# Token norm moved into the attention beats of a convolution, attention and expert kernel, its weights loaded during sampling

## The chip, the core and the metric

The kernel runs on one core of one Trainium2 chip. The metric is the time of one execution on the device in microseconds (us); before the change the median of three runs is 1440.01 us. The engines are TensorE (PE in the profile, its weight loads PEld), VectorE (DVE), ScalarE (ACT), GpSimd (POOL) and SyncE (SP, which here only issues transfers). Each works through its own queue in order, and semaphores order the engines among each other.

## What is computed

A layer of a hybrid network on 8 images of 128 channels and 32 x 32 pixels: a deformable convolution, attention over a local window with a feed-forward step, and a mixture of eight experts of which each token takes two.

```python
x = x + _L0_conv_ref(_gn(x), ...)            # group norm, sampled convolution
t = _to_tokens(x)                            # 8 images of 1024 tokens, 128 wide
t = t + _L1_attn_ref(_ln_t(t), ...)          # the part of this document
t = t + _L1_ffn_ref(_ln_t(t), ...)           # router, top 2 of 8 experts
x = _from_tokens(t, x)

def _ln_t(v, eps=1e-05):                     # the token norm
    m = jnp.mean(v, axis=-1, keepdims=True)
    s = jnp.var(v, axis=-1, keepdims=True)
    return (v - m) / jnp.sqrt(s + eps)

def _L1_attn_ref(x, ...):                    # 8 heads, window of 32 before to 32 after
    q, k, v = x @ Wq + bq, x @ Wk + bk, x @ Wv + bv
    res = softmax(q k / sqrt(32) + rel_bias) v @ Wo + bo
    xs = _layer_norm(x + res, ln1_g, ln1_b)
    res = relu(xs @ W_lin + b_lin)
    return _layer_norm(xs + res, ln2_g, ln2_b)
```

## The kernel before

The activations lie in `X`, 128 channels on the partitions and 8192 tokens in the free dimension. A *half* is 512 tokens (half an image); there are sixteen. The program goes in stages, each a block in which every engine has its own list of instructions: `front` (group norm, convolution weights), `sample_fast` (sampling; a general version beside it is jumped over with these inputs), `token_norm`, `middle` (attention, the two norms around the linear layer, the router), `experts`, `combine`.

`token_norm` loads what attention needs (SP: constants, weights, and the table `a_bias` of relative positions, which is spread out by way of a scratch tensor `toeplitz`, copied twice by POOL and masked), and norms the sixteen halves: TensorE multiplies a half by `center` (subtracts the mean, into `n_pc`), ACT squares it, TensorE multiplies by `ones` (the variance, into `n_pv`), ACT takes logarithm (`Ln`) and exponential (`Exp`, scale -0.5) for the reciprocal root, and DVE multiplies into `XA`. It has four buffers of each kind in PSUM.

`middle` begins with small products that fold biases (into the bank set `p_s`, tile `a_ps`), and with the first seven projections, `due(-1)`: Q, Q, K, K and V of half 0 and K, K of half 1. All go through the one bank `p_m` (`a_pm`), and each waits until the one before it was copied out (Q by ACT into `a_Q`, K and V by DVE). Then come 78 *beats*, written out by hand; beats 0 to 63 attend to 128 tokens each, so four beats make a half. In beat `t` TensorE does: the scores of beat t+1 (64 small products into the four banks of `a_ps`), a transpose of an output, the first projection due, eight transposes of the exponentials, `layers(t)`, the other projections due, and the mix (`a_po`) of beat t-1. DVE adds the bias to the scores (`a_E`), finds the maxima (`a_nm`) and copies; ACT takes exponentials in two lots of four heads.

`layers(t)` has in turn, for an earlier half, four steps, which use bank 0 of `a_ps` once DVE has read the scores out of it: V1 (variance of the first norm, beats 7, 11, ...), LIN (the linear layer, beats 8, 12, ...), C2 (centring of the second norm) and V2 (its variance). For LIN, POOL multiplies the half by the root into `xs` (`l_xs`); a beat after V2 it multiplies into `z` (`l_z`), and DVE adds that to `X`. POOL also scales router rows and sends them with indirect transfers, in beats of their own. The scores of beat t+2 wait (`emptied`) until `a_ps` was read by what `layers(t)` started.

## Time and profile before

| what | us |
|---|---|
| median of three runs | 1440.01 |
| the three runs | 1435.0, 1441.76, 1440.01 |
| profiled execution, first to last instruction | 1434.1 |
| end of sampling in it (last DVE step) | 542.4 |
| first product and last result of the norm stage | 546.69, 597.2 |
| first of the seven projections | 599.65 |
| first scores | 620.93 |

The profile gives one execution; its times count from the first instruction. The rows below the change are of four kinds. A row of the timeline has start, duration, engine, line, operation, the tile written and the tiles read, and in brackets how long the engine had been idle and who released it. A row of a stretch has the busy time of each engine and the mean granted clock of TensorE (1.00 is 2.4 GHz, 0.50 is 1.2 GHz). A row of the waits has who waited for whom, the sum, how often and the longest.

### The profile page before, as it was taken

To read this page: it belongs to the slowest core of one execution; us is meant where nothing else is said; L and a number is where in the kernel's file an instruction comes from. 1 tells how busy PE (TensorE), PEld (TensorE's weight loads), DVE (VectorE), ACT (ScalarE), POOL (GpSimd) and SP (SyncE) were. 2 spreads that over 40 slices of the span, in tenths; PEclk is the share of its full clock that TensorE was granted. 3 is DMA by queue.
4 is the path that set the end of the run, shared out by engine and by line. 5 is a ranking of instruction groups with operands and counts; after the bars stand their busy time and mean duration, and the time that the engine had idled before them with its cause. 6 is when DMAs were issued, how large, how long until landed. Compare 5 with 4: busy or idle time off the path is not lost. (4 is left out here: it accounts for less than half of the span.)

```text
span 1434.1 us, 41383 instructions
## 1 busy us (share of the span) xinstructions
PE 1171.0 (82%) x13398; PEld 770.8 (54%) x13399; DVE 970.0 (68%) x2351; ACT 760.7 (53%) x1971; POOL 691.8 (48%) x820
## 2 busy tenths in 40 slices
PE   3983499989898996679897887887672999999964
PEld 1552244444444442246565555555451999999963
DVE  4996889898988861257676777778765444444435
ACT  1221555555554424537875766766542677777750
POOL 3000287877787891000105555555766455555540
PEclk9996599999999998879999999999865899999985
DMA  3000000000000003021112122122211222222228
GB/s 129 0 0 12 0 1 1 0 0 0 0 0 0 0 1 118 15 48 33 43 39 52 40 61 55 45 60 60 93 38 54 56 69 67 67 67 67 67 71 327
DMA packets 67555, 66.63 MB, mean 46 GB/s; under 512 B 13135, under 2 KB 57167, under 8 KB 67175
## 3 DMA queue, kind: packets, MB, share of 16 engines
q1 hardware_dynamic: 56679, 43.14, 11.1%
q0 software_dynamic: 8448, 17.58, 3.7%
q10 hardware_dynamic: 2304, 4.20, 0.8%
q8 instruction: 85, 1.39, 0.4%
q14 instruction: 39, 0.32, 0.1%
HBM read 29.93 MB, written 23.00 MB: 37 GB/s over the span
## 5 line engine op out<-in xcount | busy, mean ns | idle before, releaser
L1637 ACT ACTIVATE a_E<-a_E,a_nm 128x96 f32<-128x96 f32 x512 | 148.4, 363 | 99.9 <-DVE a_nm L1803 99.9
L2176 ACT ACTIVATE e_hT<-e_ph,e_b 128x128 f32<-128x128 f32 x544 | 155.4, 369 | 75.6 <-PE e_ph L2133 69.9
L441 POOL TENSOR_TENSOR s_pc<-s_wide,VP 128x512 f32<-128x512 f32 x112 | 143.1, 1278 | 74.8 <-ACT s_wide L520 68.9
L674 PE MATMUL s_pbc<-s_AT,s_sel 120*128 120x512 bf16 x400 | 134.5, 386 | 33.0 <-ACT s_wide L520 17.5
L432 POOL TENSOR_TENSOR s_acc<-s_acc,s_pb 128x512 f32<-128x512 f32 x112 | 142.3, 1270 | 22.1 <-DVE s_pb L603 21.7
L2144 PE MATMUL e_py<-e_shared,e_hT 128*128 x1088 | 150.8, 282 | 1.3 <-ACT e_hT L2176 0.8
L685 PE MATMUL s_pout<-s_pa,s_opT 128*128 128x512 f32 x288 | 149.6, 600 | 0.0
L2133 PE MATMUL e_ph<-e_xT,e_w1s 128*128 128x128 f32 x1088 | 148.0, 280 | 0.4 <-DVE e_w1s L2205 0.4
L1409 POOL DMA_INDIRECT slots<-m_pay,m_pos x128 | 127.0, 992 | 39.4 <-issue 38.3
L2114 POOL DMA_INDIRECT picks<-e_yw,e_rows x136 | 134.6, 990 | 22.6 <-POOL e_tick L2112 21.0
L2144 PEld LDWEIGHTS e_py<-e_shared,e_hT 128*128 128x128 f32 x1088 | 132.6, 192 | 5.6 <-issue 2.8
L2133 PEld LDWEIGHTS e_ph<-e_xT,e_w1s 128*128 128x128 f32 x1088 | 134.5, 195 | 1.8 <-issue 0.9
L520 ACT ACTIVATE s_wide<-s_pbc 128x512 f32<-128x512 f32 x112 | 66.4, 593 | 114.4 <-PE s_pbc L674 114.4
L603 DVE TENSOR_TENSOR s_pb<-s_pbc,VP 128x512 f32<-128x512 f32 x144 | 98.3, 682 | 27.8 <-PE s_pbc L674 27.8
L690 PE MATMUL s_pout<-s_pc,s_opT 128*128 128x512 f32 x224 | 115.3, 596 | 0.0
L674 PEld LDWEIGHTS s_pbc<-s_AT,s_sel 120*128 120x128 bf16 x400 | 38.4, 98 | 132.4 <-issue 56.6
L603 DVE TENSOR_TENSOR s_pa<-s_pbc,VP 128x512 f32<-128x512 f32 x144 | 98.5, 684 | 12.1 <-PE s_pbc L674 11.5
L2205 DVE COPY e_w1s<-e_w 128x512 f32 x136 | 58.7, 432 | 69.3 <-issue 69.3
L2211 DVE TENSOR_TENSOR e_yb<-e_py,e_b 128x128 f32<-128x128 f32 x136 | 39.7, 292 | 75.3 <-PE e_py L2144 75.3
L1499 PE MATMUL a_ps<-e_shared,a_Q 32*32 32x96 f32 x4096 | 68.9, 257 | 26.4 <-issue 9.5
L1797 DVE SCALAR_TENSOR_TENSOR a_E<-a_ps,a_bias 128x768 f32<-128x768 f32 x64 | 61.1, 955 | 33.5 <-PE a_ps L1499 33.2
L1427 POOL TENSOR_TENSOR l_z<-l_c2g,l_sq 128x512 f32<-128x512 f32 x13 | 16.5, 1267 | 120.1 <-ACT l_sq L1702 120.1
(241 smaller groups left out, 2395.4 us busy)
## 6 DMA issues: line engine op xcount, KB each, us to landing
a_V<-a_VT SPq DMA_DIRECT2D x176, 68.0 KB
e_rows<-slots SPq DMA_DIRECT2D x136, 66.0 KB, 1.8
c_y<-picks SPq DMA_DIRECT2D x16, 512.0 KB, 5.6
X<-in_x SPq DMA_DIRECT2D x8, 512.0 KB, 8.2
out<-c_o ACTq DMA_DIRECT2D x16, 256.0 KB, 5.3
picks<-e_yw,e_rows POOLq DMA_INDIRECT x136, 2.3
e_w<-in_w SPq DMA_DIRECT2D x1, 2048.0 KB, 7.5
slots<-m_pay,m_pos POOLq DMA_INDIRECT x128
```

The lines of the kernel that those rows point to most:

```text
L432: nc.gpsimd.tensor_tensor(acc[j][:], before, prod_b[b % 3][:], ALU.add)\
L441: nc.gpsimd.tensor_tensor(prod_c[k][:].rearrange("p (a b) -> p a b", a=HALF), wide[k][:].rearrange("p (a b) -> p a b", a=HALF), window(n, ...
L603: dve.tensor_tensor(out[:].rearrange("p (a b) -> p a b", a=HALF), p_bc[bank_of["spread", t]][:].rearrange("p (a b) -> p a b", a=HALF), win ...
L674: pe.matmul(p_bc[bank_of["spread", t]][:], sel[:, t % 5, :], AT[j][:, t // 5, :], start=True, stop=True).then_inc(bc, 1)
L685: pe.matmul(p_out[j][:], opT[:], prod_a[a % 3][:], start=(a == 0), stop=False)\
L690: pe.matmul(p_out[j][:], opT[:], prod_c[(j * NC + i) % 2][:], start=False, stop=False)\
L1409: nc.gpsimd.indirect_dma_start(out=slots, out_offset=bass.IndirectOffsetOnAxis(ap=pos[:, c, a + k:a + k + 1].bitcast(U32), axis=0), in_=pa ...
L1637: act.activation(E[t % 2][:, o, :], E[t % 2][:, o, :], ACT.Exp, bias=nm[:, t % 2, o:o + 1]).then_inc(powered, 1)
L2114: nc.gpsimd.indirect_dma_start(out=picks, out_offset=bass.IndirectOffsetOnAxis(ap=rows[j][:, P:P + 1].bitcast(U32), axis=0), in_=yw[j][:], ...
L2133: last = pe.matmul(p_h[j % 2][:, q * P:(q + 1) * P], w1s[j % 2][:, q, :], xT[j % 2][:], start=True, stop=True)
L2144: last = pe.matmul(p_y[j % 2][:, 0:P], hT[j % 2][:, q, :], w2[:, bass.ds(e, 1), q * P:(q + 1) * P].rearrange("p o h -> p (o h)"), start=(q ...
L2176: ins = act.activation(hT[j % 2][:, q, :], p_h[j % 2][:, q * P:(q + 1) * P], ACT.Gelu, bias=b1[:, bass.ds(e, 1), q:q + 1].rearrange("p o h ...
```

## The change

`token_norm` is gone as a stage. Its loads stand in `sample_fast`, on SP behind that stage's own, and so do the table's memset, copies and masks on POOL, ahead of POOL's sampling work. What only the router and the experts need is loaded at the start of `middle`. The first three halves are normed at the start of `middle`, and the seven projections write into six banks that nothing else uses yet. The other thirteen halves are normed inside the beats, three halves ahead: half h = t/4 + 3 is centred in beat t = 0, 4, ... 48 (`centred_at`), copied out by ACT and squared by POOL; its variance is taken two beats later (`spread_at`), and POOL multiplies a beat after that.

```diff
+    def centred_at(t):
+        h = t // US + FIRST
+        return h if t % US == 0 and h < NS else None
+    def spread_at(t):
+        h = t // US + FIRST
+        return h if t % US == 2 and h < NS else None
...
+        first_c = (wide(0), wide(1), wide(0))
+        first_v = (p_o[:], p_m[:], wide(1))
+        first_bank = dict(zip(due(-1), (p_o[:], p_s[:, 1], p_s[:, 2], p_s[:, 3], p_m[:], p_s[:, 0], p_o[:])))
...
                 for t in range(BEATS):
+                    h = spread_at(t - 1)
+                    if h is not None:
+                        pool.wait_ge(n_rooted, h + 1)
+                        nc.gpsimd.tensor_tensor(tokens(h), tokens(h), nsq[:], ALU.mult).then_inc(n_normed, 1)
+                    h = centred_at(t)
+                    if h is not None:
+                        pool.wait_ge(n_copied, h - FIRST + 1)
+                        pool.wait_ge(n_normed, h)
+                        nc.gpsimd.tensor_tensor(nsq[:], tokens(h), tokens(h), ALU.mult).then_inc(n_squared, 1)
                     h = at(t, LIN)
                     if h is not None and h < LATE:
                         pool.wait_ge(inverted1, h * 2 + 2)
...
                 def product(x):
...
-                    if n:
+                    if n >= len(due(-1)):
...
                 def emptied(t):
...
+                    h = centred_at(t)
+                    if h is not None:
+                        pe.wait_ge(n_copied, h - FIRST + 1)
+                    h = spread_at(t)
+                    if h is not None:
+                        pe.wait_ge(n_logged, h + 1)
...
+                    h = centred_at(t)
+                    if h is not None:
+                        pe.matmul(p_s[:, 1], center[:], raw(h), start=True, stop=True).then_inc(n_centered, 1)
                     h = at(t, V1)
...
+                    h = spread_at(t)
+                    if h is not None:
+                        pe.wait_ge(n_squared, h + 1)
+                        pe.matmul(p_s[:, 2], ones[:], nsq[:], start=True, stop=True).then_inc(n_varied, 1)
...
                 def layers(t):
+                    h = centred_at(t)
+                    if h is not None:
+                        act.wait_ge(n_centered, h + 1)
+                        act.activation(tokens(h), p_s[:, 1], ACT.Copy).then_inc(n_copied, 1)
...
+                    h = spread_at(t)
+                    if h is not None:
+                        act.wait_ge(n_varied, h + 1)
+                        act.activation(nsq[:], p_s[:, 2], ACT.Ln, bias=eps[:]).then_inc(n_logged, 1)
...
                 def roots(t):
...
+                    h = spread_at(t)
+                    if h is not None:
+                        act.wait_ge(n_logged, h + 1)
+                        act.activation(nsq[:], nsq[:], ACT.Exp, scale=-0.5).then_inc(n_rooted, 1)
```

TensorE at the start of `middle`, before: `a_pm` is the one bank of the projections, `a_Q`'s and the K and V copies are waited for as `a_act_took` and `a_dve_took`.

```order
L1582 MATMUL a_ps<-l_vec,l_lin 128x1 [waits m_mid_in,a_cleared,a_loaded]
L1583 MATMUL a_ps<-m_wr,k_center 128x8
L1584 MATMUL a_ps<-k_ident,a_wo 128x128
L1585 MATMUL a_ps<-l_vec,k_center 128x1
L1586 MATMUL a_ps<-a_bo,k_center 128x1
L1452 MATMUL a_pm<-XA,a_wq 128x512
L1589 MATMUL a_ps<-k_center,l_woT 128x128 [waits l_bias_out]
L1452 MATMUL a_pm<-XA,a_wq 128x512 [waits a_act_took]
L1452 MATMUL a_pm<-XA,a_wk 128x512 [waits a_act_took]
L1452 MATMUL a_pm<-XA,a_wk 128x512 [waits a_dve_took]
```

The same place after: the squares of the first halves lie in `l_xs`, `l_y` and `l_z`.

```order
L1565 MATMUL a_po<-l_xs,k_ones 128x512 [waits n_squared]
L1565 MATMUL a_pm<-l_y,k_ones 128x512 [waits n_squared]
L1580 MATMUL a_ps<-k_center,l_woT 128x128 [waits l_bias_out]
L1559 MATMUL a_pt<-X,k_center 128x512 [waits n_normed]
L1414 MATMUL a_po<-XA,a_wq 128x512 [waits n_logged,n_normed,l_bias_out,a_cleared]
L1414 MATMUL a_ps<-XA,a_wq 128x512 [waits n_normed]
L1414 MATMUL a_ps<-XA,a_wk 128x512 [waits n_normed] x2
L1565 MATMUL a_pt<-l_z,k_ones 128x512 [waits n_normed,n_squared]
L1417 MATMUL a_pm<-a_wv,XA 128x128 [waits n_normed,n_logged]
L1417 MATMUL a_pm<-a_wv,XA 128x128 x3
L1414 MATMUL a_ps<-XA,a_wk 128x512 [waits n_normed]
L1414 MATMUL a_po<-XA,a_wk 128x512 [waits n_normed,a_act_took]
```

The projections no longer wait for the copy of the one before, and norm products of the first three halves stand among them.

TensorE in beat 8, the first with a LIN product, before, from the first projection to the next scores (`a_pt` are the transposes, `a_po` the mix).

```order
L1452 MATMUL a_pm<-XA,a_wq 128x512 [waits a_dve_took]
L1512 MATMUL a_pt<-k_ident,a_E 96x128 [waits a_pt_dve,a_powered]
L1512 MATMUL a_pt<-k_ident,a_E 96x128 [waits a_powered] x3
L1512 MATMUL a_pt<-k_ident,a_E 96x128 [waits a_pt_act,a_powered]
L1512 MATMUL a_pt<-k_ident,a_E 96x128 [waits a_powered] x3
L1554 MATMUL a_ps<-l_xs,l_ling 128x512 [waits l_scaled1,a_biased]
L1452 MATMUL a_pm<-XA,a_wk 128x512 [waits a_act_took]
L1530 MATMUL a_po<-a_V,a_PT 32x17 [waits a_ostored,a_scaled,a_windowed1,a_pt_act,a_pt_dve]
L1530 MATMUL a_po<-a_V,a_PT 32x17 x31
L1499 MATMUL a_ps<-e_shared,a_Q 32x96 [waits l_clipped,a_biased]
```

And after.

```order
L1414 MATMUL a_pm<-XA,a_wq 128x512 [waits n_normed,a_dve_took]
L1480 MATMUL a_pt<-k_ident,a_E 96x128 [waits a_pt_dve,a_powered]
L1480 MATMUL a_pt<-k_ident,a_E 96x128 [waits a_powered] x3
L1480 MATMUL a_pt<-k_ident,a_E 96x128 [waits a_pt_act,a_powered]
L1480 MATMUL a_pt<-k_ident,a_E 96x128 [waits a_powered] x3
L1517 MATMUL a_ps<-X,k_center 128x512 [waits a_biased]
L1525 MATMUL a_ps<-l_xs,l_ling 128x512 [waits l_scaled1]
L1414 MATMUL a_pm<-XA,a_wk 128x512 [waits n_normed,a_act_took]
L1498 MATMUL a_po<-a_V,a_PT 32x17 [waits a_ostored,a_scaled,a_windowed1,a_pt_act,a_pt_dve]
L1498 MATMUL a_po<-a_V,a_PT 32x17 x31
L1467 MATMUL a_ps<-e_shared,a_Q 32x96 [waits n_copied,l_clipped,a_biased]
```

The centring stands between the transposes and LIN, and the next scores also wait for its copy.

POOL in the beats around the first sends of router rows, before.

```order
L1409 DMA slots<-m_pay,m_pos 67584x132 x8
L1427 TENSOR_TENSOR l_z<-l_c2g,l_sq 128x512 [waits l_finished,l_kept2,l_inverted2]
L1409 DMA slots<-m_pay,m_pos 67584x132 x4
L1420 TENSOR_TENSOR l_xs<-XA,l_sq 128x512 [waits l_added,l_inverted1]
L1409 DMA slots<-m_pay,m_pos 67584x132 x4
```

And after.

```order
L1359 DMA slots<-m_pay,m_pos 67584x132 x8
L1368 TENSOR_TENSOR XA<-XA,n_nsq 128x512 [waits n_rooted]
L1386 TENSOR_TENSOR l_z<-l_c2g,l_sq 128x512 [waits l_finished,l_kept2,l_inverted2]
L1359 DMA slots<-m_pay,m_pos 67584x132 x4
L1373 TENSOR_TENSOR n_nsq<-XA 128x512 [waits n_normed,n_copied]
L1379 TENSOR_TENSOR l_xs<-XA,l_sq 128x512 [waits l_added,l_inverted1]
L1359 DMA slots<-m_pay,m_pos 67584x132 x4
```

The square, which waits for the copy of the centring (`n_copied`), stands ahead of `xs`, and the multiplication that ends a half stands ahead of `z`.

## Rows read from the trace of the kernel before

**Rows 1.** Timeline, all engines: the end of sampling to the first scores.
```profile
541.73 0.69 DVE L610 TENSOR_TENSOR X<-X,s_pout 128x512 f32<-128x512 f32 x1 [3.22 <-PE s_pout L695]
...
546.69 2.08 PE L1060 MATMUL n_pc<-X,k_center 128*128 128x512 f32 x2 [5.01 <-DMA k_ident<-in_c_ident]
...
596.54 0.69 DVE L1092 TENSOR_TENSOR XA<-n_pc,n_sq 128x512 f32 x1 [0.60 <-ACT n_sq L1082]
...
599.65 2.05 PE L1452 MATMUL a_pm<-XA,a_wq 128*128 128x512 f32 x2
...
608.41 0.75 DVE L1777 TENSOR_SCALAR e_shared<-a_pm,a_bk 128x512 f32<-128x512 f32 x1 [5.95 <-PE a_pm L1452]
...
609.21 2.08 PE L1452 MATMUL a_pm<-XA,a_wk 128*128 128x512 f32 x2 [0.92 <-DVE e_shared L1777]
...
620.93 1.30 PE L1499 MATMUL a_ps<-e_shared,a_Q 32*32 32x96 f32 x64 [0.94 <-DVE e_shared L1777]
```

**Rows 2.** Timeline, all engines: one turn of the norm stage, two halves overlapping.
```profile
563.23 0.60 ACT L1075 ACTIVATE n_sq<-n_pc 128x512 f32<-128x512 f32 x1 [0.91 <-DVE XA L1092]
563.72 0.68 ACT L1080 ACTIVATE n_sq<-n_pv,k_eps 128x512 f32<-128x512 f32 x1
...
564.44 0.63 ACT L1082 ACTIVATE n_sq<-n_sq 128x512 f32<-128x512 f32 x1
564.84 1.02 PE L1060 MATMUL n_pc<-X,k_center 128*128 x2
...
565.21 0.69 DVE L1092 TENSOR_TENSOR XA<-n_pc,n_sq 128x512 f32 x1 [2.03 <-ACT n_sq L1082]
...
565.98 0.60 ACT L1075 ACTIVATE n_sq<-n_pc 128x512 f32<-128x512 f32 x1 [0.91 <-DVE XA L1092]
```

**Rows 3.** Timeline: a LIN beat, from the transposes to the next scores.
```profile
689.46 1.04 PE L1512 MATMUL a_pt<-k_ident,a_E 128*96 128x128 f32 x8
...
689.54 1.27 POOL L1420 TENSOR_TENSOR l_xs<-XA,l_sq 128x512 f32<-128x512 f32 x1 [4.28 <-ACT l_sq L1698]
...
690.52 1.17 ACT L1637 ACTIVATE a_E<-a_E,a_nm 128x96 f32<-128x96 f32 x4 [0.17 <-DVE a_nm L1803]
...
690.96 1.10 PE L1554 MATMUL a_ps<-l_xs,l_ling 128*128 128x512 f32 x2 [0.47 <-POOL l_xs L1420]
...
692.09 0.69 ACT L1672 ACTIVATE l_y<-a_ps,l_blin 128x512 f32<-128x512 f32 x1 [0.41 <-PE a_ps L1554]
...
693.52 0.95 PE L1499 MATMUL a_ps<-e_shared,a_Q 32*32 32x96 f32 x64
```

**Rows 4.** TensorE's waits from 660 to 1000 us: sum, times, longest.
```profile
PE a_ps L1566 <- DVE a_E L1797: 12.8, 5, 2.9
PE a_ps L1550 <- DVE a_E L1797: 9.8, 5, 2.3
...
PE a_ps L1554 <- POOL l_xs L1420: 4.9, 12, 0.5
```

**Rows 5.** Timeline: POOL's first product in sampling; the copies of the bias table.
```profile
165.63 1.09 POOL L441 TENSOR_TENSOR s_pc<-s_wide,VP 128x512 f32<-128x512 f32 x1 [33.62 <-ACT s_wide L520]
...
562.19 1.59 POOL L1042 COPY a_bias<-a_bias 128x768 f32<-128x768 f32 x2 [17.08 <-DMA a_bias<-toeplitz]
```

**Rows 6.** Stretches of ten us: busy time of each engine, granted clock, transfers.
```profile
610.00:620.00 10.00, 7.52 (x14) 2.79 (x12) 2.19 (x3) 0.00 (x0) 0.00 (x0) 0.50 0.17 39
...
770.00:780.00 10.00, 6.92 (x144) 4.77 (x145) 5.63 (x17) 4.10 (x12) 6.55 (x7) 0.83 0.20 56
```

**Rows 7.** Timeline: a V2 beat and what follows it.
```profile
679.86 1.02 PE L1570 MATMUL a_ps<-l_sq,k_ones 128*128 128x512 f32 x2
...
683.99 1.27 POOL L1427 TENSOR_TENSOR l_z<-l_c2g,l_sq 128x512 f32<-128x512 f32 x1 [15.48 <-ACT l_sq L1702]
...
685.54 0.74 DVE L1847 SCALAR_TENSOR_TENSOR X<-l_z,l_vec,X 128x512 f32<-128x512 f32 x1
```

**Rows 8.** Timeline, TensorE: the first pair after an idle stretch inside the beats.
```profile
772.86 1.79 PE L1566 MATMUL a_ps<-l_y,k_center 128*128 128x512 f32 x2 [2.89 <-DVE a_E L1797]
```

More of the change, by code:

```diff
@@ L411, in _ @@
                              d["c_select"].rearrange("r b c -> r (b c)")).then_inc(w_in, 16)
+                sp.wait_ge(att.masked, 1)
+                flat = [[8 * QW + 1, QB], [2 * QW, 4], [1, 2 * REACH + 1]]
+                sp.dma_start(att.toeplitz.rearrange("i r h w -> i (r h w)"),
+                             att.bias[1][0:QB].rearrange("p r h w -> p (r h w)")).then_inc(att.rel_in, 16)
+                sp.wait_ge(att.rel_in, 16)
+                for hh in range(2):
+                    dst = bass.AP(att.toeplitz.tensor, hh * QW, flat)
+                    src = bass.AP(d["rel_bias"].tensor, hh * 4 * (2 * REACH + 1),
+                                  [[0, QB], [2 * REACH + 1, 4], [1, 2 * REACH + 1]])
+                    sp.dma_start(dst, src).then_inc(att.rel_in, 16)
@@ new lines, in _ @@
+                sp.wait_ge(att.rel_in, 48)
+                for c in range(UB):
+                    sp.dma_start(att.bias[1][c * QB:(c + 1) * QB].rearrange("p r h w -> p (r h w)"),
+                                 att.toeplitz.rearrange("i r h w -> i (r h w)")).then_inc(att.rel_in, 16)
+                for dst, src in ((const.center, "c_center"), (const.ones, "c_ones"), (const.ident, "c_ident")):
+                    sp.dma_start(dst[:], d[src]).then_inc(const.loaded, 16)
+                for dst, src in ((att.wq, "wq"), (att.wk, "wk"), (att.wv, "wv"), (att.wo, "wo"), (att.bq, "bq"),
+                                 (att.bk, "bk"), (att.bo, "bo")):
+                    sp.dma_start(dst[:], d[src]).then_inc(att.loaded, 16)
@@ L413, in _ @@
+                sp.dma_start(att.bv[:], d["bv"].partition_broadcast(P)).then_inc(att.loaded, 16)
+                for dst, src in ((lay.lin, "w_lin"), (lay.vec, "mid_vec"), (lay.wr, "wr")):
+                    sp.dma_start(dst[:], d[src]).then_inc(lay.loaded, 16)
             @block.gpsimd
             def _(pool):
+                nc.gpsimd.memset(att.bias[1][0:QB], NEG).then_inc(att.masked, 1)
                 nc.gpsimd.memset(zero[:], 0.0).then_inc(zeroed, 1)
+                nc.gpsimd.memset(const.eps[:], EPS).then_inc(att.masked, 1)
@@ L417, in chunk @@
+                pool.wait_ge(att.rel_in, 16 * (3 + UB))
+                for v in (0, 2):
+                    nc.gpsimd.tensor_copy(att.bias[v][:], att.bias[1][:]).then_inc(att.masked, 1)
+                pool.wait_ge(att.masked, 4)
+                nc.gpsimd.memset(att.bias[0][0:QB, :, :, 0:REACH], NEG).then_inc(att.masked, 1)
+                nc.gpsimd.memset(att.bias[2][(UB - 1) * QB:, :, :, QW - REACH:], NEG).then_inc(att.masked, 1)
+                pool.wait_ge(att.masked, 6)
                 def chunk(c, j, n):
@@ L904, in _ @@
                 pe.nop()
-def skewed(eng, steps, lags, body, period, first):
-    for s in range(first):
-        body(s, s % period, s // 2)
-    with eng.Fori(first // period, steps // period) as i:
-        for k in range(period):
-            body(i * period + k, k, i * (period // 2) + k // 2)
-    for s in range(steps, steps + lags):
-        body(s, s % period, s // 2)
-def within(c):
-    return not isinstance(c, int) or 0 <= c < NCH
-def some(c, n):
-    return not isinstance(c, int) or c >= n
 class AttnWeights:
@@ L1225, in middle @@
         z = sb(nc, st, "l_z", [P, CH])
+        nsq = sb(nc, st, "n_nsq", [P, CH])
+        first_sq = (xs, y, z)
         RT = RING * TPC
@@ L1630, in take @@
                     act.wait_ge(made, number[x] + 1)
-                    act.activation(Q[s % 2][:, m, :], p_m[:], ACT.Identity, bias=bq[:, m:m + 1])\
+                    act.activation(Q[s % 2][:, m, :], bank(x), ACT.Identity, bias=bq[:, m:m + 1])\
                        .then_inc(act_took, 1)
@@ L1725, in _ @@
                         take(x)
+                first_root(2)
+                act.wait_ge(bias_out, 8)
                 exps(0, 0, HEADS)
@@ L1960, in place @@
                     dve.tensor_copy(pos[:, :, ks], fpos[:, :, 0:n]).then_inc(labelled, 1)
-                for x in due(-1):
-                    if not by_act(x):
-                        take(x)
-                dve.wait_ge(aw.masked, 5)
+                first_normed(0)
+                first_normed(1)
+                for x in due(-1)[2:4]:
+                    take(x)
+                first_normed(2)
+                for x in due(-1)[4:]:
+                    take(x)
+                dve.wait_ge(aw.masked, 6)
                 soft(0)
```

244 lines of the change are left out of this document (110 added, 134 removed).

## The prediction

> **What bounds the kernel now.** I read the timeline first, at the seam between sampling and attention [rows 1]. Sampling's last step ends at 542.4 (541.73 + 0.69). Then come a norm stage of sixteen halves, first product at 546.69, last result at 597.2, and seven projections through one PSUM bank, first at 599.65. The first scores start at 620.93. So 78.5 us pass in which no engine is full: in the norm stage a half takes 2.75 us while its own work is 0.60 + 0.68 + 0.63 on ACT, twice 1.02 on TensorE and 0.69 on DVE [rows 2]; in the projections TensorE waits for each copy (0.75 on DVE) before it writes the one bank again. That is what the change can take away.
>
> Then the attention beats, 64 of them. The timeline of one LIN beat [rows 3] shows TensorE without a gap from the transposes (689.46) to the next scores (693.52) but for 0.47 us, where it waited for POOL's `xs`. Its list of waits over the stretch 660 to 1000 [rows 4] says the same: 12 waits for `xs` make 4.9 us, 5 + 5 waits for DVE's `a_E` make 22.6. TensorE's queue is therefore the path in most beats, and what is put into its queue, or what it is made to wait for, counts nearly in full. What is put on ACT and POOL counts only where TensorE waits for it.
>
> **The opening: a gain of 54.5.** The loads go into sampling. There POOL sits idle 33.62 us before its first product, and its present wait for the bias table, from the memset to the copies, is 17.08 [rows 5]; 17 fits under 34, so I price them at 0.5, between 0 and 1. What stands there afterwards is one TensorE queue of thirteen 512-column products (three centrings, three variances, seven projections) with the small bias products between. ACT's and DVE's steps of one half run under the products of the next, except twice: the first normalised half is waited for (about 0.9), and after the last product come 1.3 us until its copy is out. The level of TensorE's clock is the open size: after the idle seam a pair took 2.08, at full clock 1.02 [rows 1, 2]; the low level lasted through the present projections (granted 0.50 in 610 to 620, [rows 6]), where TensorE waits 0.92 us for a copy before a pair of 2.08 [rows 1]. The new queue has hardly any such waits, so I take the low level for the first four products and full clock for nine: 544.1 + 4 x 2.07 + 1.9 (small bias products) + 0.9 + 9 x 1.04 + 1.3 = 565.9; with two small waits for semaphores 566.4. That is 54.5 before 620.93. Bounds: all thirteen low, 45 gained; all at full clock, 59.
>
> **The beats: what is added.** Thirteen halves are now normed inside them: two products on TensorE, three ACTIVATEs, and two POOL multiplications of 1.27 each (the length of `xs`, [rows 3]). Where they stand in the queues decides.
>
> *The LIN beat, eleven times.* In beats 8, 12, ... 48 the centring of one half and the LIN product of another fall together. Both orders above show it: on TensorE the centring stands ahead of LIN, and on POOL the square `n_nsq` stands ahead of `xs`. LIN needs `xs`; `xs` stands behind the square; the square needs ACT's copy of the centring; and ACT makes that copy only after the first four exponentials of the beat. So TensorE, having made the centring, waits for a round through two engines. On the beat of [rows 3]: transposes end at 690.5, centring to 691.6, exponentials end at 691.69, copy 0.60 to 692.3 (as the square from PSUM in [rows 2]), square 1.27, `xs` 1.27, each with 0.07 to 0.15 of semaphore: LIN starts at 695.05 instead of 690.96. Behind it on TensorE stand the K projection, the mix and the next scores, and behind those DVE's softmax and ACT's second exponentials, so that the whole beat moves by 4.1. The wait of 0.47 for `xs` is inside this. Nothing covers it: DVE's routing in the same beat comes after the mix in its queue. 11 x 4.1 = 45. From below: if only the new product counted, 11 x 1.0 = 11; from above, where the exponentials start later, 4.4 each, 48.
>
> *The centring in beats 0 and 4*, without LIN: one product, 2 x 1.0 = 2, between 0 and 2.4.
>
> *The variance, thirteen times*, in the V2 beat: one product more on TensorE, 1.0 as V2's 1.02 [rows 7]. ACT makes a second logarithm (0.68) and a second root (0.63), POOL the multiplication that ends the half, ahead of `z` (683.99 to 685.26 now). `z` then ends about 2.6 later (0.68 + 0.63 + 1.27); DVE's closing step at 685.54, which started 0.3 after `z` ended, waits, and the division that TensorE needs for the next beat stands behind it. I count 1.3 a time, between 0.95 (the product alone, in the four V1 beats where DVE is late anyway) and 1.9: 13 x 1.3 = 17, from 12 to 25.
>
> *The clock.* Each LIN beat now holds an idle stretch of about 3.5 us on TensorE. The trace has a like one: after 2.89 us idle the next pair took 1.79 [rows 8], and in those ten us the mean granted clock was 0.83, which is a third of them, 3.4 us, at 1.2 GHz [rows 6]. That costs up to 1.7 a time. I take 0.8, as not every wait will do it and in four of the eleven beats TensorE waits for DVE right afterwards: 11 x 0.8 = 9, from 0 to 19.
>
> The Trainium skill has a rule against such a loop, in "TensorE: Matmul & The Clock Gate", section "HAM oscillation — how this bites in real kernels": a wait that comes in every round throttles TensorE in every round, so each round begins cold. By the rule this term would be 19, the sum 10 higher; the row above agrees for one wait of 2.89, and no run here shows it for a wait in every round.
>
> **The sum**, against the profiled execution (span 1434.1, which is 5.9 under the median of 1440.0): -54.5 + 0.5 + 45 + 2 + 17 + 9 = +19, so 1453, and on the median **1459**.
>
> **Rivals.**
> - *The clock falls in all eleven LIN beats*, 1.7 each: 19 instead of 9, so 1469. For it: the idle stretch would be longer than the 2.89 that did it. Against: half of the loss falls where TensorE waits for DVE anyway.
> - *The opening stays at the low level*: 9.5 less gained, 1468. For it: today it did for the whole of the projections; against: today's queue has gaps.
> - *About no change.* The longer beat eats the waits that TensorE has in other beats: of the 22.6 us for `a_E` [rows 4] about half goes, 11, and no clock loss follows: 1459 - 11 - 9 = 1439. For it: these waits are of DVE's routing, and DVE idles in the LIN wait. Against: the routing stands behind the mix and so moves along.
> - *Faster.* The LIN beat pays only its product, 1.2 instead of 4.1, without clock loss: 1459 - 32 - 9 = 1418. The place is LIN's wait for `xs`; the point from which it decides is 2.4 us a beat (4.1 - 19 / 11), below which the change gains. It would need `xs` to be there when the centring ends, so POOL would have to be through with the square within 1 us; its 1.27 and ACT's 0.60 speak against it. That leaves the chance that I have a queue wrong.
> - *It doesn't do what it says*: the bias table comes too late and POOL holds up sampling. It would have to take 34 us instead of 17; I give it nothing of its own.
>
> **How the numbers follow.** 1459 has a chance of 0.50; the clock 0.12, the low opening 0.08, no change 0.17, faster 0.13. Slower by over 0.5% (7 us, about what a measurement of this kernel can tell from no change) is 0.50 + 0.12 + 0.08 = 0.70, within it 0.17, faster 0.13. The range goes from 1424, which takes in no change and the near side of faster (its own 1418 stays out), to 1482, where the clock and the low opening come together: 1459 + 10 + 9.5 = 1478, and a little for the variance term. The forecast's own bounds are 1446 to 1472.
>
> **What would show it.** In the changed kernel's trace: first scores at 566, a few us either way; eleven waits of the LIN product for `l_xs`, near 3.4 us each, in the list of waits; the copy of the centring right after the first exponentials; stretches of granted clock below 1 after LIN beats; a logarithm and a root of `n_nsq` between V2 and V1. I am wrong if LIN's waits sum to less than 15 us, if the beats from first to last scores are longer by less than 50 us, or if the first scores start after 580.

## The result: 9 us slower, where 19 had been forecast

The changed kernel takes 1447.78 us (median of 8 runs, 1441.98 to 1454.19), the kernel before 1439.64 (8 runs, 1435.0 to 1443.89). The ratio is 1.0063, with a 95% interval from 1.0046 to 1.0080: slower by 6.6 to 11.5 us. The direction was forecast and the time lies in the range, but the size was not: 19 was forecast, 9.1 came. The experiments below split the 9.1 into the terms of the sum. Only one of them, the opening, is off by more than its interval, and it is off by 9.

### The profile after

The page of the changed kernel, engines and the granted clock in 40 slices of 36 us:

```profile
PE 1172.5 (81%) x13398; PEld 777.6 (54%) x13399; DVE 962.4 (67%) x2338; ACT 756.8 (52%) x1970; POOL 722.2 (50%) x844
PEclk9996699999999999989999988999855899999985
```

TensorE has as many instructions as before. The stages ahead of and behind attention have slices with a clock well under 1; attention (slices 16 to 29) has none below 8. What happens in single beats is too short for a slice and has to be read from the timeline.

The seam, TensorE (start, length, operation; in brackets the idle time ahead of it and what ended it). It answers to [rows 1]:

```profile
543.66 3.39 PE L1559 MATMUL a_pt<-X,k_center 128*128 128x512 f32 x4 [2.21 <-PEq L803]
546.84 0.42 PE L1572 MATMUL a_ps<-l_vec,l_lin 128*128 128x1 f32 x2
...
548.01 1.10 PE L1565 MATMUL a_po<-l_xs,k_ones 128*128 128x512 f32 x2
548.95 1.02 PE L1565 MATMUL a_pm<-l_y,k_ones 128*128 128x512 f32 x2
...
551.35 1.12 PE L1559 MATMUL a_pt<-X,k_center 128*128 128x512 f32 x2 [1.16 <-DVE XA L1792]
552.32 1.02 PE L1414 MATMUL a_po<-XA,a_wq 128*128 128x512 f32 x2
553.17 1.02 PE L1414 MATMUL a_ps<-XA,a_wq 128*128 128x512 f32 x2
...
561.05 0.95 PE L1467 MATMUL a_ps<-e_shared,a_Q 32*32 32x96 f32 x64 [1.67 <-DVE e_shared L1816]
```

The first scores start at 561.05 instead of 620.93. Two centrings run at a mixed clock (3.39 for both; at full clock it would be about 2, at the low level about 4), and all products of 512 columns behind them at full clock. A product's row is 1.02 long, but the next one starts 0.85 after it (552.32 to 553.17).

A LIN beat, all engines, from the transposes to the next scores. It answers to [rows 3]:

```profile
637.18 1.04 PE L1480 MATMUL a_pt<-k_ident,a_E 128*96 128x128 f32 x8
638.00 1.17 ACT L1652 ACTIVATE a_E<-a_E,a_nm 128x96 f32<-128x96 f32 x4
638.05 1.02 PE L1517 MATMUL a_ps<-X,k_center 128*128 128x512 f32 x2
639.11 0.60 ACT L1681 ACTIVATE XA<-a_ps 128x512 f32<-128x512 f32 x1
639.79 1.04 POOL L1373 TENSOR_TENSOR n_nsq<-XA 128x512 f32<-128x512 f32 x1 [5.52 <-ACT XA L1681]
640.78 1.26 POOL L1379 TENSOR_TENSOR l_xs<-XA,l_sq 128x512 f32<-128x512 f32 x1
642.10 1.20 PE L1525 MATMUL a_ps<-l_xs,l_ling 128*128 128x512 f32 x2 [3.02 <-POOL l_xs L1379]
643.09 1.91 PE L1414 MATMUL a_pm<-XA,a_wk 128*128 128x512 f32 x2
```

The round of the prediction can be followed row by row: centring on TensorE, copy on ACT, square on POOL, only then `xs`, then LIN, with 3.02 us of waiting on TensorE. The square took 1.04, not the 1.27 that was assumed from `xs`. Behind the wait the K projection took 1.91 instead of 1.02: the clock has fallen.

TensorE's waits from 555 to 1035 us (sum, times, longest), against [rows 4]:

```profile
PE a_ps L1525 <- POOL l_xs L1379: 37.8, 12, 3.4
PE a_ps L1537 <- DVE a_E L1836: 13.9, 5, 2.9
PE a_ps L1521 <- DVE a_E L1836: 12.2, 5, 2.6
```

The waits for `xs` went from 4.9 to 37.8; those for `a_E` did not shrink (22.6 before, 26.1 now).

Each LIN beat as a stretch of its own, from its scores to the next ones (length; busy time and instructions of TensorE, its loads, DVE, ACT, POOL; granted clock; transfers). Four of the changed kernel:

```profile
606.12:617.83 11.71, 8.50 (x145) 4.39 (x145) 3.25 (x4) 6.65 (x19) 2.26 (x2) 0.76 0.01 3
635.03:645.92 10.89, 7.70 (x145) 4.04 (x145) 4.21 (x8) 6.63 (x19) 2.26 (x2) 0.87 0.01 2
664.45:676.30 11.85, 8.55 (x146) 4.41 (x146) 4.32 (x9) 6.42 (x18) 2.26 (x2) 0.75 0.00 1
...
726.64:736.24 9.60, 6.39 (x146) 3.58 (x146) 4.24 (x10) 5.51 (x17) 5.18 (x9) 1.00 0.01 2
```

and the first two of them in the kernel before:

```profile
665.17:671.21 6.04, 5.66 (x144) 3.30 (x144) 3.07 (x4) 5.36 (x17) 1.27 (x1) 1.00 0.08 18
...
687.55:693.52 5.97, 5.50 (x144) 3.30 (x144) 3.10 (x5) 5.36 (x17) 1.27 (x1) 1.00 0.06 14
```

With hardly more instructions the beat takes 10.7 to 12.0 us instead of 6, at a granted clock of 0.75 to 0.88 instead of 1.00. So it is in ten of the eleven; the fifth (the last row above) waited 3.2 us as well, kept its clock and took 9.60. Cut in this way, the eleven LIN beats sum to 123.8 us in the changed kernel and 64.8 in the one before: 5.4 longer each.

### The profile page after: what moved, and what is told of

Same layout as the page of the kernel before. It is cut to its first block and busy times, and to the rows that moved or that the text cites. A ratio compares the mean times of both kernels' runs of the same rounds, so it can differ in the third digit from the quotient of the medians.

```text
span 1446.9 us, 41344 instructions
## 1 busy us (share of the span) xinstructions
PE 1172.5 (81%) x13398; PEld 777.6 (54%) x13399; DVE 962.4 (67%) x2338; ACT 756.8 (52%) x1970; POOL 722.2 (50%) x844
## 5 line engine op out<-in xcount | busy, mean ns | idle before, releaser
L2221 ACT ACTIVATE e_hT<-e_ph,e_b 128x128 f32<-128x128 f32 x544 | 155.4, 369 | 77.2 <-PE e_ph L2178 75.5
L636 DVE TENSOR_TENSOR s_pa<-s_pbc,VP 128x512 f32<-128x512 f32 x144 | 98.5, 684 | 12.3 <-PE s_pbc L707 11.8
L1368 POOL TENSOR_TENSOR XA<-XA,n_nsq 128x512 f32<-128x512 f32 x13 | 16.5, 1270 | 149.8 <-ACT n_nsq L1729 149.8
```

What stands on the lines that cost most here:

```text
L636: dve.tensor_tensor(out[:].rearrange("p (a b) -> p a b", a=HALF), p_bc[bank_of["spread", t]][:].rearrange("p (a b) -> p a b", a=HALF), win ...
L2221: ins = act.activation(hT[j % 2][:, q, :], p_h[j % 2][:, q * P:(q + 1) * P], ACT.Gelu, bias=b1[:, bass.ds(e, 1), q:q + 1].rearrange("p o h ...
```

## The experiments

All ratios are to the kernel before, measured beside it on the same chip; microseconds are the difference of two ratios times 1440. An interval of a ratio is 2 to 5 us to either side, in one case 7.

### Two second profiles: how far does one execution repeat?

> The kernel before once more, for a second profile: where do its executions (1435.0 to 1443.9) differ? Theory: the seam and the beats repeat within 1 us (first scores 620.9, last scores 1022.3), and what differs lies behind the last scores, where TensorE waits for transfers. Rival: the beats themselves differ by 3 us or more from one execution to the next.

> The changed kernel once more, for a second profile, as was done for the kernel before: how far do the beats from the first to the last scores repeat? Theory (single executions differ by 5 in the beats and by 5 behind them): 465 to 475 for the beats against 469.8, and the eleven LIN beats within 3 of 123.8. Rival (the LIN beats' excess is itself of one execution): they differ by over 6.

The stretch from the first to the last scores in one row each, columns as above. The kernel before, first profile and second:

```profile
620.93:1022.26 401.33, 337.87 (x8994) 225.28 (x8995) 302.83 (x842) 276.29 (x795) 159.61 (x204) 0.97 0.20 49
```
```profile
618.98:1025.81 406.83, 347.29 (x8995) 233.79 (x8995) 302.54 (x841) 276.50 (x795) 160.83 (x205) 0.93 0.20 48
```

The changed kernel, first and second:

```profile
561.05:1030.85 469.80, 374.10 (x9046) 241.17 (x9047) 305.51 (x850) 297.06 (x834) 188.45 (x229) 0.92 0.17 43
```
```profile
560.17:1036.73 476.56, 380.31 (x9046) 246.11 (x9047) 306.68 (x849) 296.93 (x834) 187.94 (x229) 0.91 0.17 42
```

For the kernel before the rival is right: the beats of two executions differ by 5.5 us, with the same instructions, and TensorE's busy time differs by 9.4. The column that moved with it is the granted clock, 0.97 against 0.93: twice the missing share times the length is 24 us at the low level in one and 57 in the other. The seam did not repeat within 1 us either: the first scores differ by 2.0. In the changed kernel the beats differ by 6.8 (476.56 is just outside what was expected), the eleven LIN beats by only 1.2 (123.8 and 125.0). Behind the last scores there were 411.8 and 412.8 us before, 416.1 and 410.1 after: no difference beyond what repeats differ by. So the excess of the LIN beats belongs to the kernel, and a term of less than 5 us cannot be read from one pair of profiles. The means of the two profiles give -59.4 for the opening (first scores), +69.1 for the beats and +0.7 behind them.

### `xs` ahead of the square

```diff
                     h = at(t, LIN)
                     ...
                         nc.gpsimd.tensor_tensor(xs[:], tokens(h), sq1[:], ALU.mult).then_inc(scaled1, 1)
+                    h = centred_at(t)
+                    if h is not None:
+                        pool.wait_ge(n_copied, h - FIRST + 1)
+                        pool.wait_ge(n_normed, h)
+                        nc.gpsimd.tensor_tensor(nsq[:], tokens(h), tokens(h), ALU.mult).then_inc(n_squared, 1)
```

(and these lines taken away above it)

> The POOL order changed and nothing else: in the LIN beat xs stands ahead of the square of the centred half. Theory (order): TensorE's wait for xs in the eleven LIN beats, 37.8 us in all against 4.9 before, comes only from that order, and the low clock behind it comes from that wait. The eleven beats, 5.4 us longer each than before, then keep only their product, 1.1: 11 x 4.3 = 47 less, about 1401 us, waits of LIN for xs near 5 us again, granted clock 1.0 in those beats. Rival (the wait moves): ACT's copy of the centring, 0.60 between the two halves of the exponentials, holds up Relu and the second exponentials, so that the beat keeps 2 us or more of its excess: 1410 to 1425. A second rival: the square, now later, holds up the variance product two beats on: waits of the variance product for n_nsq, 1420 or more.

Measured: 1406.31 us, ratio 0.9773 (0.9740 to 0.9806), 42 us less than the changed kernel. The first LIN beat in the timeline:

```profile
608.99 1.28 POOL L1374 TENSOR_TENSOR l_xs<-XA,l_sq 128x512 f32<-128x512 f32 x1 [4.29 <-ACT l_sq L1721]
...
609.77 1.02 PE L1517 MATMUL a_ps<-X,k_center 128*128 128x512 f32 x2
...
610.64 1.02 PE L1525 MATMUL a_ps<-l_xs,l_ling 128*128 128x512 f32 x2
...
611.49 1.02 PE L1414 MATMUL a_pm<-XA,a_wk 128*128 128x512 f32 x2
```

Centring, LIN and the K projection stand 0.85 apart, at full clock, without a wait. The order on one queue was the cause. The 42 us are 5 less than the 47 expected, though the LIN beats fell by all of it and more, to 73.8: the other beats take 354.6 us, against 346.0 and 351.6 in the two profiles of the changed kernel. In four of the eleven `xs` is still late for LIN, by 0.3 to 1.4 us (and by 2.3 in beat 52, which has no centring): on POOL the norm's multiplication, `z` and the routing steps or sends stand ahead of it there.

### The waiting time filled with idle products

```diff
                         pe.matmul(p_s[:, 1], center[:], raw(h), start=True, stop=True).then_inc(n_centered, 1)
+                        if at(t, LIN) is not None:
+                            for _ in range(3):
+                                pe.matmul(p_s[:, 2], center[:], raw(h), start=True, stop=True)
```

> TensorE makes three products more (center by the raw half, into a bank that nobody reads) between the centring and LIN in the eleven LIN beats, where it now waits about 3.0 us; no other engine does anything else. It prices the clock alone. Theory (the granted clock falls because of that wait, and the beat's later products at the low level cost 1.3 us each time): clock 1.0 in those beats, LIN starts where it did, 11 x 1.3 = 14 less, about 1434 us. Rival (the low level costs nothing, since TensorE's later products lie beside the exponentials and the softmax): 1445 to 1450 with the clock at 1.0. Rival (the clock falls for another reason): clock still 0.7 to 0.85 in the LIN beats and 1448 or more.

Measured: 1438.35 us, ratio 1.0007 (0.9989 to 1.0026). The same LIN beat:

```profile
604.12:613.72 9.60, 8.96 (x152) 4.73 (x152) 3.06 (x4) 5.84 (x18) 2.26 (x2) 1.00 0.01 3
```

More work and a shorter beat: 9.60 instead of 11.71, at clock 1.00. LIN starts 7.0 after the scores, as in the changed kernel. All eleven now show 1.00 and sum to 106.5 instead of 123.8 and 125.0, so the low level cost 17.3 to 18.5 in them, 1.6 each. The whole kernel gained 8.1 by the ratio (4 to 12 with both intervals), about half. That is the size of the prediction's term, which had two reasons: that not every wait would lower the clock, and that part of the loss falls where TensorE waits for DVE anyway. The first did not hold, ten of eleven did; whether the second did, and where the other half was given back, is not shown. The profiles can't tell: the other beats take 350.8 us here, against 346.0 and 351.6 with the low clock.

### The variance, with and without the stall

Left out in both: the variance product, logarithm, root and final multiplication; with `xs` first the square, too.

```diff
-                        pe.matmul(p_s[:, 2], ones[:], nsq[:], start=True, stop=True).then_inc(n_varied, 1)
...
-                        act.activation(nsq[:], p_s[:, 2], ACT.Ln, bias=eps[:]).then_inc(n_logged, 1)
...
-                        act.activation(nsq[:], nsq[:], ACT.Exp, scale=-0.5).then_inc(n_rooted, 1)
...
-                        nc.gpsimd.tensor_tensor(tokens(h), tokens(h), nsq[:], ALU.mult).then_inc(n_normed, 1)
```

> On top of the kernel with xs first: the second half of the in-beat norm is left out (the square, the variance product, its logarithm and root, and the final multiplication, thirteen times each), so thirteen halves are only centred; what is computed differs in this. Centring and its copy stay. It prices what the prediction put at 17 (1.3 for each of thirteen), against the 1406 of xs first. Theory (product only): after the reorder TensorE's queue is the path in most beats, so the variance costs its product, 13 x 1.0 = 13: 1393. Rival (as predicted, with z's delay): 17 to 20 less, 1386 to 1389. Rival (hidden): by the beats of the changed kernel, where the V2 and V1 beats grew by only 4 to 8 in all, 5 less, 1401.

> The changed kernel (square ahead of xs, so LIN waits as it does there) without the variance product, its logarithm and root and the multiplication that ends a half, thirteen times each; what is computed differs in this. The square stays. With xs first the same part cost 20 us. Theory (the stall pays for it: in the four microseconds that LIN waits, ACT, DVE and POOL get ahead, so TensorE's waits in the next beats shrink by about what the variance adds): 3 to 8 less than the changed kernel's 1448, 1440 to 1445. Rival (the two add up, and the profiles mislead): 17 to 20 less, 1428 to 1431.

Measured with `xs` first: 1384.2 us, ratio 0.9636 (0.9609 to 0.9663), 19.7 us below the kernel with it. The 17 of the prediction, product and delay of `z` together, lies in the interval (14 to 26), the product alone (13) just outside. Where it lies is only in part where the prediction put it: by the two profiles the eleven V2 and V1 beats give back 11.0 us, and the eleven LIN beats another 6.3 (73.8 to 67.5), since without the multiplication and the square `xs` is no longer late. Measured with the stall: 1431.94 us, ratio 0.9966 (0.9942 to 0.9989), 14.0 below the changed kernel. Neither the 3 to 8 nor the 17 to 20 that were expected: the intervals leave open whether the stall hides some 6 us of the variance or none, and the square, which stays here, is a part of the difference too. What they exclude is that the stall pays for it, which the beats of one pair of profiles had suggested (V2 and V1 beats only 4 to 8 longer in all). That reading fell.

### The centring product

On top of the last kernel with `xs` first and no variance, ACT copies the raw half:

```diff
-                        pe.matmul(p_s[:, 1], center[:], raw(h), start=True, stop=True).then_inc(n_centered, 1)
...
-                        act.wait_ge(n_centered, h + 1)
-                        act.activation(tokens(h), p_s[:, 1], ACT.Copy).then_inc(n_copied, 1)
+                        act.activation(tokens(h), raw(h), ACT.Copy).then_inc(n_copied, 1)
```

> On top of the kernel without the variance: the centring product in the beats is left out too; ACT copies the raw half instead of the product's result, in the same place, so TensorE has nothing of the in-beat norm left, and what is computed differs in this as well. It splits the 52 us by which the kernel without the variance (ratio 0.9636) lies below the kernel before into the opening and the thirteen centring products, which the prediction put at -54 and at 13. Theory (in the LIN beat the product fills TensorE's old wait of 0.5 for xs, so it costs 0.3 to 0.4 there): 3 to 6 less than the 1384.2 of that kernel, about 1379 to 1381, and the opening alone is worth 57. Rival (as predicted, 1.0 each): 11 to 13 less, 1372. Rival (it is free): 1384.

Measured: 1376.6 us, ratio 0.9564 (0.9529 to 0.9599): 10.4 less, 0.8 a product, between the theory and the rival and nearer to the rival; but with both intervals it is 4 to 17, which takes in both. The two profiles speak for the theory where it was made: the eleven LIN beats give back 3.1 (67.5 to 64.4), 0.3 each. Beats 0 and 4 give back 3.2, and the other 3.6 of the 9.9 lie in beats without a centring, within what repeats differ by. Of the whole in-beat norm only ACT's copies are left here, and the beats are back where they were:

```profile
560.09:958.97 398.88, 338.40 (x8995) 227.07 (x8996) 303.32 (x842) 281.82 (x808) 159.69 (x204) 0.96 0.20 51
```

398.9 against 401.3 and 406.8 before. So this kernel prices the opening alone (less whatever ACT's copies cost): 62.8 us (57.7 to 67.8) by the ratio, 59.9 by the first scores (560.09 against a mean of 619.96).

### The opening taken apart

One PSUM bank for the first seven projections again:

```diff
-        first_bank = dict(zip(due(-1), (p_o[:], p_s[:, 1], p_s[:, 2], p_s[:, 3], p_m[:], p_s[:, 0], p_o[:])))
+        first_bank = {}
...
-                    if n >= len(due(-1)):
+                    if n:
...
-                pe.wait_ge(n_logged, 1)
+                pe.wait_ge(n_logged, 2)
```

> The changed kernel with its seven first projections through one PSUM bank again, each waiting for the copy of the one before it; all else stays. Theory: 0.9 of waiting (the 0.92 of the old seam) before six of seven products, less one that falls beside a variance product: first scores 5 later, at 566, 1453 in all. Rival (the clock is lost with it): with waits of 0.9 before products of 1.0 the clock stays or falls low, and the products cost 2.08: 10 to 12 later, 1459. Rival (the bank was never the limit, the normalised halves are): within 1 us of 561.

Measured: 1453.21 us, ratio 1.0128 (1.0107 to 1.0150), first scores at 566.76. Products and waits alternate:

```profile
553.03 1.13 PE L1414 MATMUL a_pm<-XA,a_wq 128*128 128x512 f32 x2 [0.78 <-ACT a_Q L1646]
554.93 1.12 PE L1414 MATMUL a_pm<-XA,a_wk 128*128 128x512 f32 x2 [0.78 <-ACT a_Q L1646]
...
563.67 2.05 PE L1414 MATMUL a_pm<-XA,a_wk 128*128 128x512 f32 x2 [0.89 <-issue]
```

The theory holds at the first scores, 5.7 us; the ratio rose by 9.4, with an interval of 4 to either side. The clock holds until the last projection, and falls there. So the rival of the lost clock holds for one product only, and this bears on the prediction. TensorE waits 0.8 to 0.9, once 1.6, before five of the seven projections here, and 0.8 to 1.2 before six of them in the old seam; yet the granted clock is 1.00 in the one and 0.50 in the other:

```profile
550.00:555.00 5.00, 3.17 (x7) 1.04 (x7) 0.91 (x2) 2.60 (x4) 0.00 (x0) 1.00 0.58 135
```
```profile
605.00:610.00 5.00, 3.31 (x4) 1.00 (x4) 0.75 (x1) 0.69 (x1) 0.00 (x0) 0.50 0.00 0
```

The first row is of this kernel, the second of the kernel before. The norm stage of the kernel before agrees with the first: from 558 us on every second product waited 0.7 to 0.8, and from 590 to 595 the granted clock was 1.00. So waits of this length do not by themselves keep TensorE at the low level.

The loads at the start of the attention part again, constants and weights first as before the change, and ACT waiting only for the epsilon column and not for the whole table:

```diff
 def sample_fast ... sp:
-                sp.wait_ge(att.masked, 1)
-                ... (bias table, constants, weights, layer weights)
 def middle ... sp:
                 sp.sem_clear(done)
+                ... (constants, weights, layer weights, bias table)
 def sample_fast and middle ... pool: the table's memset, copies and masks moved likewise
 def middle ... act:
-                act.wait_ge(aw.masked, 6)
+                act.wait_ge(aw.masked, 2)
```

> The changed kernel with its loads (constants, weights, bias table and POOL's copies of it) at the start of the attention part again, in the order that they had there, instead of in sampling; all else stays. Theory (the loads were hidden before by the norm stage, and are now on the path by the bias table): constants 3 later, weights about 552, bias table ready near 567, so the first softmax starts 5 to 6 later than 562: 1453 to 1454, and first scores at 566. Rival (with the idle stretch the low clock comes back for the thirteen products): 10 or more later, 1458 or more. Rival (loads were free): within 1 us.

Measured: 1456.23 us, ratio 1.0138 (1.0104 to 1.0173). TensorE at the seam:

```profile
545.52 3.78 PE L1559 MATMUL a_pt<-X,k_center 128*128 128x512 f32 x4 [5.10 <-DMA k_ident<-in_c_ident]
550.97 0.35 PE L1572 MATMUL a_ps<-l_vec,l_lin 128*128 128x1 f32 x2 [1.67 <-DMA m_wr<-in_wr]
...
564.95 0.95 PE L1467 MATMUL a_ps<-e_shared,a_Q 32*32 32x96 f32 x64 [1.67 <-DVE e_shared L1816]
```

First scores 3.9 later, from the constants and weights; the low clock did not come back with the longer idle stretch (granted 1.00 from 550 to 560), so the rival's mechanism failed as well. The bias table, on which the expectation rested, was not on the path: POOL had it at 560.3, ahead of the first scores, since its wait was 12.2 here and not the 17.1 of [rows 5]. The time rose by 10.8 by the ratio, the rival's size, with an interval of 5 either way, so more than the 3.9 may be lost behind the seam, by what is not shown; this profile's beats took 479.7 us, its LIN beats 122.5. Together the loads and the banks are worth about 10 of the 60 us at first scores; the other 50, by subtraction, are the thirteen halves that are no longer normed ahead of it.

### The centring in the C2 beat, and two better versions

The centring one beat later:

```diff
 def centred_at(t):
-        return h if t % US == 0 and h < NS else None
+        return h if t % US == 1 and h < NS else None
```

> The centring, its copy and the square stand one beat later, in the C2 beat, where POOL has no product of its own; the order within each beat is as in the changed kernel. Theory (order): the LIN beat is as before the change, C2 pays one product, 1.0: about 1401 us, the same as with xs first, within 4. Rival (the stall is of the round through ACT and POOL, wherever it stands): the C2 beat becomes longer by 2 us or more, 1415 or more, with waits of TensorE in the C2 beat for the layers' y or of the variance product for n_nsq.

Measured: 1415.08 us, ratio 0.9837 (0.9787 to 0.9887). In seven of the eleven LIN beats the stall is gone (5.7 to 7.8 us), in four the beat takes 9 to 11:

```profile
701.45 1.26 POOL L1368 TENSOR_TENSOR XA<-XA,n_nsq 128x512 f32<-128x512 f32 x1 [9.27 <-ACT n_nsq L1729]
702.68 1.26 POOL L1386 TENSOR_TENSOR l_z<-l_c2g,l_sq 128x512 f32<-128x512 f32 x1
704.02 0.95 POOL L1340 TENSOR_SCALAR m_pay<-m_pay,m_inv,m_nb 128x128 f32<-128x128 f32 x1
...
711.40 1.27 POOL L1379 TENSOR_TENSOR l_xs<-XA,l_sq 128x512 f32<-128x512 f32 x1
```

There POOL's routing steps, sixteen of them, stand between `z` and `xs`, and the multiplication of the norm ahead of both; LIN waited 3.56 for this `xs`. The time is the rival's (1415 or more) and not the theory's (1401), but the rival's mechanism did not come: the eleven C2 beats sum to 93.5 against 82.2 before, 1.0 each, as the theory had it. So the round through ACT and POOL does not stall wherever it stands. What the theory missed are the four LIN beats; the row points to the next neighbour in the queue, the multiplication.

On top of `xs` first, the multiplication that ends a half moved behind `z` on POOL:

```diff
                         nc.gpsimd.tensor_tensor(z[:], c2g[:], sq2[:], ALU.mult).then_inc(scaled2, 1)
+                    h = spread_at(t - 1)
+                    if h is not None:
+                        pool.wait_ge(n_rooted, h + 1)
+                        nc.gpsimd.tensor_tensor(tokens(h), tokens(h), nsq[:], ALU.mult).then_inc(n_normed, 1)
```

> Xs first, and also z ahead of the multiplication that ends a half. Theory (z's delay of 1.27, for which DVE's closing step waits 1.2 in the V1 beats, is part of the 17 that was predicted): 4 to 7 less than xs first, 1400 to 1402. Rival (the delay lies under DVE's other work, since the closing step is not what TensorE waits for): the same as xs first, 1404 to 1408. Rival (the multiplication, now later, meets POOL's sends and delays the next xs): 2 or more above xs first.

Measured: 1398.74 us, ratio 0.9753 (0.9734 to 0.9772): 2.9 less than `xs` first by the ratio, 7.6 by the medians, which were not measured side by side. A gain as the theory has it is not clear of no change.

On top of that, the variance in the C2 beat, so that the multiplication falls into the V2 beat, where POOL has no product of the layers:

```diff
 def spread_at(t):
-        return h if t % US == 2 and h < NS else None
+        return h if t % US == 1 and h < NS else None
```

> The kernel with xs first and z ahead of the multiplication (1398.7), with the variance one beat earlier, in the C2 beat: then the multiplication that ends a half runs on POOL in the V2 beat, where POOL has no product of the layers, and neither z nor the sends stand behind it. Theory (the remaining excess of the V1 beats is POOL's): 3 to 6 less, 1393 to 1396. Rival (the product and ACT's two steps cost the same wherever they stand): 1397 to 1401. Rival (C2's own two ACTIVATEs hold up the logarithm, and the next scores wait for it): 1403 or more.

Measured: 1393.8 us, ratio 0.9671 (0.9651 to 0.9691), against 0.9753: 11.8 us less by the ratio (8 to 16 with both intervals; 4.9 by the medians), more than the 3 to 6 expected, and 47 below the kernel before. It is the fastest version here that computes the same. TensorE's waits for POOL's `xs` are down to 0.6 us in two beats, the eleven LIN beats sum to 67.7 (70.8 in the version above), the V1 beats to 77.2 (82.8), the V2 beats to 65.1 (70.7); the C2 beats, 90.5 (79.2), took most of it over. All beats of the two profiles differ by 3.1 only, so how the gain splits is not shown.

## Why the prediction was wrong in size

The kernels form a ladder on which each step takes away one term of the sum. Ratios, and the steps between them times 1440:

| kernel | ratio | step | measured | the prediction's term |
|---|---|---|---|---|
| changed kernel | 1.0063 | | | |
| waits filled | 1.0007 | clock | 8.1 | 9 |
| `xs` first | 0.9773 | LIN's wait | 33.7 | 45 - 11 x 1.0 = 34 |
| no variance | 0.9636 | variance, `z` | 19.7 | 17 |
| no centring | 0.9564 | centring product | 10.4 | 11 + 2 = 13 |
| kernel before | 1 | opening and loads | -62.8 | -54.5 + 0.5 = -54 |
| sum | | | +9.1 | +19 |

Every term of the beats is right within 3 us, and the interval of a step is 4 to 6 to either side. Two of these agreements are in part luck: the variance is 3 more and the centring 3 less than forecast, and 6 us of the variance's step were found in the LIN beats, where the prediction has none of it. The order of the ladder matters by as much: with the stall in place the variance is 14.0 instead of 19.7. **The step that failed is the opening**: its gain was put at 54.5 and measured as 62.8 (57.7 to 67.8) by the ratio, and as 59.4 to 59.9 by the first scores. What was mis-sized in it is the time of the thirteen products, above all the choice of the low level for four of them. The bound of 59 for "all at full clock" is near the value that came by luck only: two products were not at full clock, and the others cost less than that bound has for them. Its working, term by term, against the timeline of the seam above:

- *Four products at the low level, 8.3 us.* Two centrings took 3.18 to the next start, the two variances behind the bias products 1.80: 5.0, so 3.3 too much. TensorE was back at full clock after two products, and not only because its constants were there: with the loads late it had been idle for 5.10 instead of 2.21, and the two centrings took 3.78 instead of 3.39, those behind them again full clock. The choice was made from the old seam, where TensorE waited before nearly every product at the low level. That inference does not hold: with one bank waits of the same kind stood in the new queue, and the granted clock was 1.00 from 550 to 560. Why the old seam stayed at 0.50 is open.
- *Nine products at 1.04.* The others took 8.0 together, and in a queue they start 0.85 to 0.86 apart: the row's length is not the pitch. 1.3 too much. The rows behind the sum gave lengths only; the starts of two products that follow each other without a wait would have given the pitch.
- Start 0.4 earlier, bias products 0.3 shorter, waits 0.1 longer. Together 566.4 becomes 561.1. The loads, put at 0.5, cost nothing that shows: sampling's last product starts at 540.43, in the kernel before at 540.66.

The remaining 3 or 4 us between the first scores (59.4 to 59.9) and the ratio (62.8) are within its interval and are not explained.

Point by point:

- *The LIN beat, 4.1 each.* Right. At full clock the eleven beats are 3.8 to 3.9 longer than before (106.5 against 64.8 and 63.7); the square is 0.2 shorter than assumed. Eleven waits of 3.0 to 3.4, the copy behind the first exponentials, LIN behind the square: all as written.
- *The clock.* In the beats the rival was right, in the time the forecast. Ten of the eleven LIN beats show a granted clock below 1, and the eleven lose 17.3 to 18.5, the rival's 19; 8.1 of that reached the end of the kernel. That the forecast's 9 is so near is partly luck, since one of its two reasons failed. The rule of the Trainium skill, "TensorE: Matmul & The Clock Gate", section "HAM oscillation — how this bites in real kernels", that a wait in every round makes each round begin cold, holds here in ten rounds of eleven, in each of two profiles, and each time another one was left out. The price of 19 that the sum would have by it is about right for the beats and too high for the time.
- *The rival of no change.* Its mechanism did not come: the waits for `a_E` stayed (22.6 to 26.1 us), and the clock did fall.
- *The faster rival.* LIN had to pay its product only; it did so as soon as two instructions changed places. The break-even of 2.4 us a beat agrees with this: the changed kernel pays 5.4 with the clock, `xs` first about 0.9 (73.8 against 64.3), and is faster than the kernel before.
- *The opening at the low level.* It did not come. The argument against it, that today's queue has gaps, was not what decided: with one bank the gaps came back and the low level only for the last projection.
- *The profiled execution.* The sum was made against one that was 5 us below the median. Its beats were 5.5 shorter than in the second profile, at a higher granted clock, so that rows of the same kernel could have made the sum some 5 us larger or smaller.
- *The signs.* None of the three signs of being wrong came: LIN's waits sum to 37.8, the beats are 69.1 longer, the first scores start at 561.05.

## What to carry to other kernels

Work moved from a stage of its own into a loop pays where it stands in each engine's queue: here one multiplication ahead of another on POOL cost 42 us, 33.7 as a wait and 8.1 as lost clock, more than the rest of the in-beat norm together (19.7 and 10.4). Before such a move, ask of every queue what the new instruction waits for, and who waits for the one behind it; then put first what another engine needs first. And a queue of products is summed by the distance of their starts, not by the length of their rows; at which clock it will run cannot be read off the waits in it alone.

## What was not expected of the hardware

- Three idle products in a wait of 3 us made eleven beats 1.6 us shorter each on the mean: the granted clock had been 0.75 to 0.88 in ten of them, and was 1.00 in all of them then. And a wait of 3.2 us did not always cost the clock: in each profile of the changed kernel one LIN beat kept it.
- With waits near 0.8 us before most products one seam ran at a granted clock of 0.50 (the kernel before), another at 1.00 (one bank).
- Two executions of the kernel before differ by 5.5 us in some 400 us of beats, with the same instructions, at a mean granted clock of 0.97 and 0.93.
- A square of one tile by itself took POOL 1.04 us, the product of two tiles of the same shape 1.26.
